# A two-layer graph network on one core: the last norm's bias moved into the pass before, one table split in two, unused products left out

## What was changed

Pass 3 adds `ln_b` to `x1` in its slot, after the rows are normalized (`bias_rows`), and stores `x1` and `h2` into a table each, of 96 columns, instead of side by side. Its slots for the node rows go from three to four; the fourth lies under the masks `same` of the first edge units, and its first load waits until they have been used. Pass 4 loads the two tables by themselves, `x1` three steps later than the rest, adds `x1` without the bias, has six output banks instead of five, one slot fewer for `before`, another order of VectorE's calls with one step more before the end, and no unused products. `KEPT` is 0, so every step goes through the tables and the steps run in their old order.

```diff
+KEPT = 0
+FIRST_KEPT = STEPS - KEPT
-        both = dram("both", (N, 2 * D))
+        x1_kept = dram("x1_kept", (N, D))
+        h2_kept = dram("h2_kept", (N, D))
...
         def third_pass():
+            def rows_in(n):
+                if n >= FIRST_KEPT:
+                    return kept_of(n)[:, 0:2 * T * D]
+                return of_masks[:, 0:2 * T * D] if n % 4 == 3 else in_rows[:, n % 4, :]
...
                     def load(n):
-                        s = n % 3
-                        if n >= 3:
-                            sp.wait_ge(rows_turned, 2 * (n - 2))
-                            sp.wait_ge(kept[s], arrivals(n - 3, 3))
+                        s = n % 4
+                        if n >= 4:
+                            sp.wait_ge(rows_turned, 2 * (n - 4 + 1))
+                            if n - 4 < FIRST_KEPT:
+                                sp.wait_ge(kept[s], 2 * arrivals(n - 4, 4))
+                        if n >= FIRST_KEPT:
+                            sp.wait_ge(summed, masks_under(KEPT_AT + (n - FIRST_KEPT + 1) * 3 * T * D))
+                        elif n == 3:
+                            sp.wait_ge(summed, masks_under(2 * T * D))
...
                     def keep(n):
-                        s = n % 3
-                        sp.wait_ge(rows_normed, 2 * (n + 1))
-                        for a, b in pieces(n):
-                            sp.dma_start(rows_of(both, n, a, b, 0, 2 * D),
-                                         in_rows[a:b, s, :].rearrange("p (t d) -> p t d", t=T)).then_inc(kept[s], 16)
+                        s = n % 4
+                        if n < FIRST_KEPT:
+                            sp.wait_ge(rows_biased, n + 1)
+                            for a, b in pieces(n):
+                                sp.dma_start(rows_of(x1_kept, n, a, b), by_tile(rows_in(n)[a:b, 0:T * D], T))\
+                                    .then_inc(kept[s], 16)
+                                sp.dma_start(rows_of(h2_kept, n, a, b), by_tile(rows_in(n)[a:b, T * D:2 * T * D], T))\
+                                    .then_inc(kept[s], 16)
...
+                    def bias_rows(n):
+                        p = lines(n)
+                        dve.wait_ge(rows_normed, 2 * (n + 1))
+                        x1 = by_tile(rows_in(n)[0:p, 0:T * D], T)
+                        nc.vector.tensor_tensor(x1, x1, per_column(lnb[0:p, :], p, T),
+                                                ALU.add).then_inc(rows_biased, 1)
...
-                    def step(t, new, rows, gated, summing, finished):
+                    def step(t, new, rows, normed, gated, summing, finished):
                         counted = new is not None or rows is not None
+                        if normed is not None:
+                            bias_rows(normed)
                         if gated is not None:
                             gates(gated)
...
-                        step(t, number(t, 0), number(t, ROWS_BEHIND), number(t, 4), number(t, 5), number(t, 6))
+                        step(t, number(t, 0), number(t, ROWS_BEHIND), number(t, ROWS_BEHIND + 2), number(t, 4), number(t, 5),
+                             number(t, 6))
...
         def fourth_pass():
-            in_rows = piece(of_masks, 4, 2 * T * D)
-            hid_rows = piece(of_masks, 4, T * D)
-            agg_rows = piece(of_masks, 4, T * D)
-            biased_rows = piece(of_masks, 5, T * D)
-            result_rows = piece(of_masks, 4, T * D)
             taken[0] = 0
             cols = piece(work, 4, H * P)
-            OUTS = 5
+            h2_rows = piece(work, 4, T * D)
+            hid_rows = piece(work, 3, T * D)
+            agg_rows = piece(work, 4, T * D)
+            x1_rows = piece(work, 4, T * D)
+            result_rows = piece(work, 3, T * D)
...
+            OUTS = 6
...
-                        if n >= 4:
-                            sp.wait_ge(biased, n - 3)
-                            sp.wait_ge(product, 2 * (n - 3))
+                        if n < FIRST_KEPT:
+                            if i >= 4:
+                                sp.wait_ge(product, 2 * (places[i - 4] + 1))
+                            for a, b in pieces(n):
+                                sp.dma_start(by_tile(h2_rows[a:b, i % 4, :], T), rows_of(h2_kept, n, a, b))\
+                                    .then_inc(h2_in[i % 4], 16)
+
+                    def load_x1(j):
+                        n = order[j]
+                        if n < FIRST_KEPT:
+                            i = number(j)
+                            if i >= 4:
+                                sp.wait_ge(result, places[i - 4] + 1)
+                            for a, b in pieces(n):
+                                sp.dma_start(by_tile(x1_rows[a:b, i % 4, :], T), rows_of(x1_kept, n, a, b))\
+                                    .then_inc(x1_in[i % 4], 16)
...
-                    ticks(STEPS, (0, load), (7, store))
+                    ticks(STEPS, (0, load), (3, load_x1), (8, store))
...
-                    def bias(n):
-                        p, s = lines(n), n % 4
-                        dve.wait_ge(loaded[s], arrivals(n, 4))
-                        if n >= 5:
-                            dve.wait_ge(result, n - 4)
-                        v = in_rows[0:p, s, :].rearrange("p (t d) -> p t d", t=T)
-                        nc.vector.tensor_tensor(by_tile(biased_rows[0:p, n % 5, :], T), v[:, :, 0:D],
-                                                per_column(lnb[0:p, :], p, T), ALU.add).then_inc(biased, 1)
...
-                    def step(new, loading, old, last):
+                    def step(new, old, last):
+                        if old is not None:
+                            stats2(old)
+                            moments2(0, old)
+                            moments2(1, old)
+                            moments2(2, old)
                         if last is not None:
                             scale(last)
-                        if old is not None:
-                            stats2(old)
+                        if new is not None:
+                            add(new)
                         if last is not None:
                             finish(last)
                         if old is not None:
-                            moments2(0, old)
-                            moments2(1, old)
-                            moments2(2, old)
-                        if new is not None:
-                            add(new)
-                        if loading is not None:
-                            bias(loading)
-                        if old is not None:
                             shift2_by(old)
 
-                    at_lags(STEPS, (0, 2, 3, 5), step)
+                    at_lags(STEPS, (0, 3, 6), step)
...
-                    def keep_warm(n):
-                        if n % 2 == 0:
-                            warm(2)
-
                     pe.wait_ge(ones_set, 1)
-                    warm(9)
-                    ticks(STEPS, (1, turn), (2, multiply), (2, keep_warm))
+                    ticks(STEPS, (1, turn), (2, multiply))
```

More of the change, by code:

```diff
@@ L431, in per_column, with kept_of, masks_under @@
             return values.rearrange("p (a d) -> p a d", a=1).broadcast_to([p, t, D])
+        of_masks = same[:, :, :].rearrange("p e i -> p (e i)")
+        KEPT_AT = 2 * T * D
+        def kept_of(n):
+            at = KEPT_AT + (n - FIRST_KEPT) * 3 * T * D
+            return of_masks[:, at:at + 3 * T * D]
+        def masks_under(columns):
+            return -(-columns // (Q * P))
         def warm(count):
@@ L1079, in third_pass @@
             scattered = [sem(f"c_scattered{s}") for s in range(3)]
-            loaded = [sem(f"c_loaded{s}") for s in range(3)]
-            kept = [sem(f"c_kept{s}") for s in range(3)]
+            loaded = [sem(f"c_loaded{s}") for s in range(4)]
+            kept = [sem(f"c_kept{s}") for s in range(4)]
             stored = [sem(f"c_stored{s}") for s in range(2)]
             rows_added = sem("c_rows_added")
+            rows_biased = sem("c_rows_biased")
             rows_normed = sem("c_rows_normed")
@@ L1140, in store @@
                     def store(n):
                         s = n % 2
[L1142 to L1145, removed]
+                        if n < FIRST_KEPT:
+                            sp.wait_ge(rows_copied, 2 * (n + 1))
+                            for a, b in pieces(n):
+                                sp.dma_start(rows_of(before, n, a, b), by_tile(rows_out(n)[a:b, :], T))\
+                                    .then_inc(stored[s], 16)
@@ L1147, in _ @@
                     ticks(UNITS, (3 + ROWS_BEHIND, keep), (ROWS_BEHIND, load), (0, load_attr), (4 + ROWS_BEHIND, store))
-                    for s in range(3):
-                        sp.wait_ge(kept[s], arrivals(max(range(s, STEPS, 3)), 3))
+                    for s in range(4):
+                        sp.wait_ge(kept[s], 2 * arrivals(max(range(s, FIRST_KEPT, 4)), 4))
```

(121 more changed lines are left out.)

74 lines of the change are left out of this document (35 added, 39 removed).

## The program it belongs to

```python
h = jnp.maximum(_layernorm(x), 0.0)
x = x + _L0_gnn_ref(h, ...)              # two convolutions with a mean over the neighbours
h = jnp.maximum(_layernorm(x), 0.0)
x = x + _L1_gnn_ref(h, ...)

def _L1_gnn_ref(x, ...):                 # x here is the h above
    messages = _gelu(edge_input @ mW1 + mb1) @ mW2 + mb2
    gates = sigmoid(_gelu(edge_input @ gW1 + gb1) @ gW2 + gb2)
    aggregated = segment_sum(messages * gates, dst, num_segments=N)
    update = _gelu(concatenate([x, aggregated]) @ uW1 + ub1) @ uW2 + ub2
    h = x + update
    return (h - mu) * rsqrt(var + 1e-05) * ln_g + ln_b
```

## Baseline

| | before |
|---|---|
| time, median of 3 runs | 1902.16 us (1897.64 to 1908.46) |
| time of the profiled execution | 1898.89 us |
| its span in the profile | 1897.3 us |
| busy share of the span: PE, DVE, ACT, POOL | 79%, 58%, 53%, 68% |
| DMA | 464.20 MB, mean 245 GB/s |
| granted TensorE clock, mean | 0.882 |

### One profiled run, no edit

One profiled execution on the slowest core, in us unless ns is written; L12 is line 12 of the kernel. 1 busy time (PEld: TensorE's weight loads), 2 busy tenths in 40 slices (PEclk: granted clock), 3 DMA queues, 4 the chain that ended last, 5 costly groups with the idle time before them and its releaser, 6 DMA issues. The chain is left out here.

```text
span 1897.3 us, 30588 instructions
## 1 busy us (share of the span) xinstructions
PE 1506.4 (79%) x9094; PEld 1199.2 (63%) x9094; DVE 1109.9 (58%) x4786; ACT 1003.8 (53%) x2550; POOL 1291.2 (68%) x1239
## 2 busy tenths in 40 slices
PE   3778888867669887877765799999889888888885
PEld 1556776746547765655653487777677775666664
DVE  3545777746223323232321787777777765888887
ACT  2556777836322222222221488787777763565564
POOL 5777777777777777777777777777777762333333
PEclk8777989977779888888887899998989998999998
DMA  9999999843289999967662488877777768999993
GB/s 248 266 261 278 272 252 269 232 121 112 80 257 303 307 306 307 295 193 220 197 194 67 148 268 270 270 269 243 264 246 253 240 237 308 325 315 319 325 318 131
DMA packets 371979, 464.20 MB, mean 245 GB/s; under 512 B 258292, under 2 KB 284148, under 8 KB 371752
## 3 DMA queue, kind: packets, MB, share of 16 engines
q1 hardware_dynamic: 326756, 381.60, 65.3%
q0 software_dynamic: 43904, 77.15, 13.9%
q10 hardware_dynamic: 1156, 3.50, 0.6%
HBM read 260.42 MB, written 205.01 MB: 245 GB/s over the span
## 5 line engine op out<-in xcount | busy, mean ns | idle before, releaser
L436 PE MATMUL psum<-ones,ident 128*128 128x512 f32 x468 | 235.0, 646 | 69.7 <-DVE work L1175 25.9
L1552 POOL TENSOR_TENSOR rstd<-var_eps,minus_half 128x8 f32<-128x8 f32 x49 | 111.7, 2279 | 208.8 <-DVE var_eps L1605 208.8
L467 POOL DMA_INDIRECT third<-work,row_i x196 | 199.1, 1016 | 69.7 <-issue 57.0
L462 POOL DMA_INDIRECT work<-first,src_i x196 | 196.2, 1001 | 62.5 <-issue 59.1
L467 POOL DMA_INDIRECT second<-work,half_i x196 | 197.3, 1007 | 59.7 <-issue 58.2
L467 POOL DMA_INDIRECT first<-work,half_i x196 | 195.9, 999 | 59.7 <-issue 58.2
L462 POOL DMA_INDIRECT work<-second,src_i x196 | 194.0, 990 | 62.2 <-issue 58.2
L751 ACT ACTIVATE work<-work,shift,rstd 128x96 f32<-128x96 f32 (+1 forms) x392 | 150.2, 455 | 102.3 <-DVE shift L720 102.2
L455 DVE SCALAR_TENSOR_TENSOR aggs<-follows,aggs,psum 97x128 f32<-97x128 uint8 x585 | 198.4, 339 | 1.7 <-PE psum L822 0.9
L1670 ACT ACTIVATE same<-psum,shift,rstd 128x96 f32<-128x96 f32 (+1 forms) x392 | 132.0, 443 | 124.6 <-DVE shift L1614 124.6
L436 PEld LDWEIGHTS psum<-ones,ident 128*128 128x128 f32 x468 | 92.8, 211 | 163.0 <-issue 113.6
(11 more groups left out here) (128 smaller groups left out, 3753.2 us busy)
## 6 DMA issues: line engine op xcount, KB each, us to landing
work<-in_x SPq DMA_DIRECT2D x96, 384.0 KB
work<-first SPq DMA_DIRECT2D x48, 768.0 KB
work<-second SPq DMA_DIRECT2D x48, 768.0 KB
both<-work SPq DMA_DIRECT2D x48, 768.0 KB
same<-both SPq DMA_DIRECT2D x48, 768.0 KB
first<-fill SPq DMA_DIRECT2D x25, 750.0 KB
second<-fill SPq DMA_DIRECT2D x25, 750.0 KB
third<-zeros SPq DMA_DIRECT2D x25, 750.0 KB
```

The costliest lines, as they stand in the source:

```text
L436: nc.tensor.matmul(by_tile(bank(7, 512)), ident[:, :], ones[:, :].rearrange("p (a i) -> p a i", a=1).broadcast_to([P, Q, P]), start=True, ...
L462: pool.indirect_dma_start(to[:, k, :], None, table, at).then_inc(done, 16)
L467: pool.indirect_dma_start(table, at, of[:, k, :], None).then_inc(done, 16)
L1552: pool.tensor_tensor(rstd2[:, s, :], var_eps2[:, s, :], minus_half[:, :], ALU.pow)\
```

## A guess before measuring

The prediction took VectorE to bound pass 4, then the DMA, and GpSimd to be always issuing in pass 3. Its terms, 11 + 5 - 3 - 2, made 11 us faster: 1891 us, range 1868 to 1920.

## On the chip

Change in run time: +0.44%.

| | before | after |
|---|---|---|
| time, median | 1900.65 us (13 runs) | 1910.61 us (13 runs) |
| ratio, 95% interval | | 1.0044 (1.0030 to 1.0059) |
| span of the profiled execution | 1897.3 us | 1908.4 us |
| passes 1 and 2 | 1045.4 us | 1049.0 us |
| pass 3 | 525.4 us | 547.9 us |

A forecast was written before the change was run, and what follows sets the result against it.

The forecast's parts named there:

- pass 3 would hide the bias, at a loss of 3 us: Pass 3: VectorE takes 0.96 us more a step, mostly hidden because GpSimd never stops issuing; 3 us lost.
- VectorE as the limit before and the DMA after: Pass 4: VectorE, busy 89 of 100 us, would need about 4.6 us a step, so the DMA becomes the limit.
- 11 us from the steps: Pass 4's 49 steps: DMA-bound steps save 15 us at best, counted as 11 since bytes stay and row packets halve.
- 5 from the end: Pass 4's drain after the last load, where VectorE alone sets the pace: a gain of about 5 us.
- 2 for the clock: Pass 4: without the unused products the clock may fall to 0.87, TensorE needing 5.2 us a step; 2 us lost in dips.
- VectorE's wait for the root: Pass 4: VectorE waits 35.1 us for GpSimd's root, 0.7 us a step; two big operations placed before the shift cover most.
- the 4.6 forecast for VectorE's own work: Pass 4: with the bias gone and the root wait mostly covered, VectorE needs about 4.6 us a step.
- the 5.85 of full DMA engines: Pass 4: with DMA engines full instead of at 0.945, a step takes about 5.85 us.
- The prediction's own TensorE work: Pass 4: TensorE's own work is about 4.7 us a step at clock 0.97, some 80% of a DMA-bound step.
- the feared case: Pass 4: clock sinks to 0.7, TensorE needs 6.5 us a step, loads held back 0.35 us a step; about 1920 us.

## Review

### Why the prediction was wrong

The forecast was 11 us faster, 1891 us; the measured ratio is 1.0044, about 10 us slower (1910.61 us, inside the stated range but on the other side of the kernel before). It lay on the wrong side because of one term.

1. **The step that failed: pass 3 would hide the bias, at a loss of 3 us.** The prediction read GpSimd's rows (269.2 us busy and 79 us of issue gaps in 350 us) as a sign that GpSimd sets the pace there and VectorE has room. That was right: other work of the same length in the bias's place cost nothing. What failed is the assumption, not stated, that VectorE's work leaves GpSimd's own instructions as they are. GpSimd sets the pace, so whatever lengthens its instructions is paid in full, and the bias lengthens them. It is an addition of 128x768 with both inputs in SBUF, the memory where the kernel keeps its tiles; an indirect DMA instruction (GpSimd's gather or scatter of 128 rows) that begins while such an addition runs is held until it ends, and takes about 1.5 us instead of 0.97. Before there was one such addition in a step of pass 3, after there are two: between 1100 and 1500 us the DMA instructions over 1.2 us went from 17 to 51, of which 47 began within one of these two and 4 within a narrower addition with both inputs in SBUF; each ended 0.82 to 0.87 us after the addition. Over the whole pass GpSimd's gathers and scatters grew from 393.1 to 416.5 us (mean 1003 to 1063 ns, 392 of them), and pass 3 from 525.4 to 547.9 us. That is a loss of 22.5 us where the prediction counted 3, and the main cause of the measured outcome.

2. **What shows it.** With the bias replaced by six batch statistics of the same x1 at the same place, at least as long on VectorE (1.05 us) but with one input in SBUF (and the bias missing from the output), pass 3 took 517.9 us with 4 DMA instructions over 1.2 us in the same stretch, and the kernel 1880.4 us, 0.9912 (0.9874 to 0.9951) of before. The other way round, the old kernel with nothing but one more wide addition in pass 3, for which nobody waits, took 1919.8 us, 1.0108 (1.0072 to 1.0143), with 52 instructions over 1.2 us. With the bias back in pass 4 and all else as changed, pass 3 took 521.8 us, so the tables, their smaller packets and the fourth slot cost nothing there. That it is the second input in SBUF, and not the length or the output, shows in two operations of 0.55 us that both write 128x384 to SBUF: over all seven traces the addition with both inputs in SBUF held all 68 DMA instructions that began well inside it, the multiplication with one input in PSUM, TensorE's output memory, none of 70.

 The Trainium skill has the rule, on its page "SBUF — State Buffer", in "Who interferes with whom": "A DVE instruction with two SBUF inputs contends with a GpSimd instruction that reads SBUF", and, by the same section, one with at most one SBUF input doesn't, outside the 2-port perf modes. The traces agree: the additions hold the DMA instructions, which take their row numbers from SBUF (68 of 68), and the statistics and the multiplication with one input in PSUM (0 of 70) don't. Had the prediction asked which of VectorE's operations in pass 3 have two inputs in SBUF, the sign would have been in reach.

3. **Pass 4: right in the sum, not in every part.** The prediction had VectorE as the limit before and the DMA after, 11 us from the steps and 5 from the end, less 2 for the clock. Pass 4 got 15.0 us shorter. VectorE's wait for the root fell from 35.1 to 6.9 us, as forecast. From one of VectorE's scalings (its multiplication by `ln_g`, once a step) to the next, about half of the steps took 4.7 us, close to the 4.6 forecast for VectorE's own work, but the others up to 9.5: between 1640 and 1850 us the mean fell from 6.18 to 6.01 us, not to the 5.85 of full DMA engines. That is about 8 us over the pass; the other 7 lie at its start and end (the last five intervals took 19.9 us instead of 27.8). The DMA engines did not fill up (a share of 0.91 to 0.93, against 0.94 to 0.95 before). What held them is open: ScalarE waited 61.4 us of 200 for a result slot that a store had still to free, and SyncE, which issues loads and stores in one list, waited 81.9 us of the same 200 for a slot of `x1`; no run varied either. The gain needs two parts of the change together: with the bias back in pass 4 the pass took 328.1 us, and with the bias out but five output banks 333.6 us, both longer than the 326.5 us of before.

4. **The unused products: right that leaving them out costs little.** The granted clock of pass 4 fell from 0.97 to 0.87, as the prediction allowed. But putting the products back together with the five banks did not bring the clock back (0.88 to 0.90), and pass 4 took 344.1 us; with five banks alone it took 333.6 us, with six 311.5 us. The sixth bank, which the prediction did not price, is thus worth 22.1 us of pass 4; the 10.5 us left for the products are not clear of the noise. The prediction's own TensorE work, 4.7 us a step at a clock of 0.97, was too high by its rows: 85.2 busy us of 100 are 5.2 us a step, and 59.8 us over 49 steps take 1.2 us of that away, which leaves about 4; it measured 4.7 us at 0.87. So the feared case, a clock of 0.7 with TensorE at 6.5 us a step, was priced too high as well. It didn't come; the time ended slower for another reason.

5. **The sum.** In the profiled executions: 22.5 us lost in pass 3, 15.0 gained in pass 4, and 3.6 us in passes 1 and 2, whose code is the same and whose length differed by up to 4.5 us between the traces. That makes 11.1 us, as the spans have it.

### What to carry to other kernels

Where an engine's idle time is nearly all "issue", as GpSimd's was in pass 3, it may be the limit of its stage, and work moved into that stage has to be judged by what it does to that engine, also through SBUF, not only by the free time of the engine that runs it. Beside GpSimd's indirect DMAs, list VectorE's operations with two inputs in SBUF: here one more wide one a step cost 22.5 us in the changed kernel and 27.7 us in the kernel before, over 49 steps, while statistics of the same length cost nothing. An operation of this kind is better placed in a pass where GpSimd has slack, or, where the program allows it, given one input in PSUM; the first is the kernel with the bias back in pass 4, which was no faster than the kernel before (1.0009), and the second was not run.

### What the runs showed of the hardware that was not expected

- A held DMA instruction is not slowed in proportion: whatever part of the addition was still to run, it ended 0.81 to 0.87 us after the addition, in all 381 cases of the seven traces in which it began at least 0.03 us into an addition of 128x768 or 128x384 with both inputs in SBUF and 0.2 us or more before its end. The 21 that began in the first 0.027 us of one kept their usual length of at most 1.00 us.
- A second addition right behind the first does not hold the instruction again: in 15 of the 26 cases in which the bias held one between 1100 and 1500 us, the addition of 128x384 with both inputs in SBUF followed the bias at once, and the instruction still ended 0.82 to 0.87 us after the bias.
- The same busy share of TensorE went with different clocks: 85 busy us of 100 with 0.97 to 0.98 granted in pass 4 of before, and 83 to 85 with 0.88 to 0.90 in the changed kernel with the products put back, where these us held fewer matmul records (437 and 448 instead of 504 and 484). What sets them apart is open; no run here varied it alone.
